# New step orders for all five engines: values one iteration ahead, weights in order of use

### What does this kernel compute?

```python
x = x + tanh(g_xattn) * xattn(layernorm(x), ctx, ctx)      # banded softmax, Wq Wk Wv Wo
nodes = {-1: layernorm(x)}
for c in range(6):
    q = ew[c,0] * (nodes[in_q] @ We[eq] + be[eq])
    k = ew[c,1] * (nodes[in_k] @ We[ek] + be[ek])
    v = ew[c,2] * (nodes[in_v] @ We[ev] + be[ev])
    nodes[c] = act_w[c] * mha(q, k, v, Wq[c], Wk[c], Wv[c], Wo[c]) + q
x = x + tanh(g_ffn) * (layernorm(nodes[5]) * ln_g + ln_b)
```

### Which lines change?

All four engine lists are written anew, and so are the places of the prep steps and the transfer list. What the lists do differently:

- `v/00`, the values of chain 0's next cross stage, moves from between `keys/10` and `M/16` at the end of an iteration to behind `cross_out/11`, near its start; `split/00`, which splits the context that it needs, moves forward with it, on VectorE to just ahead of `normalize/01`. A split now waits until the keys and values of the job before are projected.
- The first round of the cross stage is `S0` with T0 to T3 and the second `S1` with T4 to T7 (before: `S1` first). After the iteration's boundary TensorE does T0, T1 and S1 before `turn/01`, where it did T4, `turn/01`, T5, S0.
- `k/02` moves ahead of `M/10`, and `v/16` from stage 5's part of the list to the place that `v/00` had.
- The rows bo, ln_g, ln_b are fetched behind the other starting loads and have a semaphore of their own; VectorE scales them ahead of its ninth prep step. The node weights are staged in the order of first use, those of nodes 0 and 1 first.

```diff
     "pe": """
-        S1/10 cross_out/01 T4/10 turn/01 T5/10 S0/10 T6/10 k/01 T7/10 qh/01 T0/10 T1/10 T2/10 S0/01 T3/10 M/10 T0/01
-        cross_out/11 v/01 T1/01 k/02 T2/01 turn/11 T3/01 qh/11 k/11 M/01 S0/11 edge/02 node_out/02 k/12 T0/11 qh/02
+        S0/10 cross_out/01 T0/10 T1/10 S1/10 turn/01 T2/10 k/01 T3/10 qh/01 T4/10 T5/10 T6/10 S0/01 T7/10 k/02 M/10
+        T0/01 cross_out/11 v/00 T1/01 v/01 T2/01 turn/11 T3/01 k/11 qh/11 M/01 S0/11 k/12 edge/02 node_out/02 T0/11
...
-        node_out/16 T1/06 qh/16 T2/06 keys/00 T3/06 S0/16 M/06 edge/07 last_out/07 T0/16 turn_back/07 q/00 T1/16
-        S1/00 T2/16 keys/10 T3/16 v/00 M/16 T4/00 turn/10 edge/17 T5/00 S0/00 T6/00 v/10 T7/00 last_out/17 T0/00
-        T1/00 T2/00 turn_back/17 T3/00 q/10 M/00
+        edge/16 T0/06 node_out/16 T1/06 T2/06 qh/16 T3/06 S0/16 M/06 edge/07 last_out/07 T0/16 turn_back/07 T1/16
+        q/00 T2/16 S0/00 v/16 keys/10 T3/16 T0/00 turn/10 M/16 T1/00 S1/00 T2/00 edge/17 T3/00 v/10 T4/00
+        last_out/17 T5/00 T6/00 turn_back/17 T7/00 q/10 M/00
     """,
     "dve": """
-        X4/10 X5/10 X6/10 cross_out/01 D4/10 moments/01 X7/10 D5/10 normalize/01 T4/10 D6/10 T5/10 turn/01 D7/10
+        X0/10 X1/10 X2/10 X3/10 D0/10 D1/10 cross_out/01 T0/10 moments/01 T1/10 D2/10 D3/10 split/00 normalize/01
+        X4/10 X5/10 turn/01 T2/10 D4/10 X6/10 T3/10 X7/10 D5/10 T4/10 D6/10 k/01 T5/10 D7/10 T6/10 X0/01 T7/10 X1/01
...
     "pool": """
-        D4/10 moments/01 D5/10 D6/10 D7/10 D0/10 D1/10 D2/10 D3/10 D0/01 D1/01 D2/01 moments/11 D3/01 D0/11 D1/11
+        D0/10 D1/10 moments/01 D2/10 D3/10 D4/10 D5/10 D6/10 D7/10 D0/01 split/00 D1/01 D2/01 moments/11 D3/01 D0/11
...
+def in_order_of_use():
+    uses = []
+    for st in whole(ORDER["pe"]):
+        if weight_of(st) and weight_of(st) not in uses:
+            uses.append(weight_of(st))
+    return sorted(uses, key=lambda use: use[0] >= 2)
...
-for c in range(NODES):
-    ITEMS += [(c, WQH, WIRES[c]["eq"]), (c, WK, WIRES[c]["ek"]), (c, WV, WIRES[c]["ev"]), (c, WQ, None), (c, WO, None)]
+ITEMS += [(c, w, WIRES[c][EDGE_OF[w]] if w in EDGE_OF else None) for c, w in in_order_of_use()]
...
+            for n in range(4):
+                stage(n)
+            stage(4)
+            load_ctx(0, 1)
+            load_x(0, 1)
             for i, name in enumerate(("bo", "ln_g", "ln_b")):
-                sp.dma_start(rows[:, i, :], on_all(a[name], D)).then_inc(consts_in, 16)
+                sp.dma_start(rows[:, i, :], on_all(a[name], D)).then_inc(rows_in, 16)
...
-            dve.wait_ge(consts_in, 7 * 16)
+            dve.wait_ge(consts_in, 4 * 16)
...
+                if i == ROWS_WITH:
+                    need(rows_in, 3 * 16)
+                    nc.vector.tensor_scalar(rows[:, 0, :], rows[:, 0, :], gates[:, 0:1], None, ALU.mult)
...
                 if st.kind == "split":
                     dve.wait_ge(ctx_loaded[z], 16 * (st.job + 1))
+                    for kind in ("keys", "v"):
+                        if st.job:
+                            need(*at("projected", Step(kind, z, CROSS, 0, st.job - 1)))
```

More of the change, by code:

```diff
@@ L67 @@
     "pe": """
-        S1/10 cross_out/01 T4/10 turn/01 T5/10 S0/10 T6/10 k/01 T7/10 qh/01 T0/10 T1/10 T2/10 S0/01 T3/10 M/10 T0/01
-        cross_out/11 v/01 T1/01 k/02 T2/01 turn/11 T3/01 qh/11 k/11 M/01 S0/11 edge/02 node_out/02 k/12 T0/11 qh/02
-        T1/11 v/11 T2/11 S0/02 T3/11 v/02 M/11 edge/12 T0/02 node_out/12 T1/02 qh/12 k/04 T2/02 S0/12 T3/02 k/03
-        M/02 edge/03 T0/12 node_out/03 T1/12 qh/03 v/12 T2/12 S0/03 T3/12 k/13 M/12 edge/13 T0/03 node_out/13 T1/03
-        qh/13 k/14 T2/03 S0/13 v/03 T3/03 v/04 M/03 T0/13 edge/04 T1/13 node_out/04 T2/13 v/13 T3/13 qh/04 M/13
@@ L73 @@
-        S0/04 v/14 edge/14 node_out/14 T0/04 v/15 T1/04 qh/14 T2/04 S0/14 T3/04 k/06 M/04 edge/05 T0/14 node_out/05
-        k/05 T1/14 qh/05 v/06 T2/14 S0/05 T3/14 k/15 turn/00 M/14 edge/15 T0/05 node_out/15 T1/05 v/05 T2/05 qh/15
-        T3/05 S0/15 M/05 edge/06 node_out/06 T0/15 qh/06 T1/15 v/16 T2/15 S0/06 T3/15 k/16 M/15 edge/16 T0/06
-        node_out/16 T1/06 qh/16 T2/06 keys/00 T3/06 S0/16 M/06 edge/07 last_out/07 T0/16 turn_back/07 q/00 T1/16
-        S1/00 T2/16 keys/10 T3/16 v/00 M/16 T4/00 turn/10 edge/17 T5/00 S0/00 T6/00 v/10 T7/00 last_out/17 T0/00
@@ L78 @@
-        T1/00 T2/00 turn_back/17 T3/00 q/10 M/00
+        S0/10 cross_out/01 T0/10 T1/10 S1/10 turn/01 T2/10 k/01 T3/10 qh/01 T4/10 T5/10 T6/10 S0/01 T7/10 k/02 M/10
+        T0/01 cross_out/11 v/00 T1/01 v/01 T2/01 turn/11 T3/01 k/11 qh/11 M/01 S0/11 k/12 edge/02 node_out/02 T0/11
+        v/11 T1/11 qh/02 T2/11 S0/02 T3/11 v/02 M/11 edge/12 T0/02 node_out/12 T1/02 qh/12 k/04 T2/02 S0/12 T3/02
+        k/03 M/02 edge/03 T0/12 node_out/03 T1/12 v/12 qh/03 v/03 T2/12 S0/03 T3/12 k/13 M/12 edge/13 T0/03
@@ new lines @@
+        node_out/13 T1/03 qh/13 v/13 T2/03 S0/13 T3/03 v/14 M/03 edge/04 T0/13 node_out/04 T1/13 qh/04 v/04 T2/13
+        S0/04 T3/13 k/14 M/13 edge/14 T0/04 node_out/14 T1/04 qh/14 v/15 T2/04 S0/14 T3/04 k/05 M/04 edge/05 T0/14
+        node_out/05 T1/14 qh/05 k/16 T2/14 S0/05 T3/14 k/15 M/14 edge/15 T0/05 node_out/15 v/06 T1/05 qh/15 T2/05
+        v/05 S0/15 turn/00 T3/05 k/06 M/05 edge/06 T0/15 node_out/06 T1/15 qh/06 T2/15 S0/06 T3/15 keys/00 M/15
+        edge/16 T0/06 node_out/16 T1/06 T2/06 qh/16 T3/06 S0/16 M/06 edge/07 last_out/07 T0/16 turn_back/07 T1/16
@@ L79 @@
+        q/00 T2/16 S0/00 v/16 keys/10 T3/16 T0/00 turn/10 M/16 T1/00 S1/00 T2/00 edge/17 T3/00 v/10 T4/00
+        last_out/17 T5/00 T6/00 turn_back/17 T7/00 q/10 M/00
     """,
     "dve": """
-        X4/10 X5/10 X6/10 cross_out/01 D4/10 moments/01 X7/10 D5/10 normalize/01 T4/10 D6/10 T5/10 turn/01 D7/10
-        X0/10 X1/10 T6/10 X2/10 D0/10 k/01 T7/10 D1/10 X3/10 T0/10 D2/10 T1/10 D3/10 T2/10 X0/01 T3/10 X1/01 X2/01
-        D0/01 X3/01 split/00 R/10 D1/01 T0/01 cross_out/11 D2/01 moments/11 D3/01 T1/01 normalize/11 T2/01 k/02
@@ L84 @@
[L84 to L93, removed]
@@ L94 @@
-        normalize/10 D1/16 moments/07 D2/16 T1/16 D3/16 normalize/07 X4/00 T2/16 X5/00 X6/00 D4/00 T3/16 keys/10
-        X7/00 D5/00 D6/00 T4/00 T5/00 D7/00 R/16 turn/10 X0/00 T6/00 X1/00 D0/00 X2/00 T7/00 D1/00 X3/00 T0/00 D2/00
-        T1/00 D3/00 T2/00 T3/00 moments/17 normalize/17 R/00
+        X0/10 X1/10 X2/10 X3/10 D0/10 D1/10 cross_out/01 T0/10 moments/01 T1/10 D2/10 D3/10 split/00 normalize/01
+        X4/10 X5/10 turn/01 T2/10 D4/10 X6/10 T3/10 X7/10 D5/10 T4/10 D6/10 k/01 T5/10 D7/10 T6/10 X0/01 T7/10 X1/01
@@ new lines @@
+        D0/01 k/02 X2/01 X3/01 R/10 D1/01 T0/01 cross_out/11 D2/01 moments/11 D3/01 T1/01 normalize/11 T2/01 turn/11
+        moments/00 T3/01 k/11 X0/11 X1/11 R/01 D0/11 k/12 X2/11 X3/11 D1/11 T0/11 node_out/02 D2/11 T1/11 D3/11
+        T2/11 X0/02 T3/11 X1/02 D0/02 D1/02 X2/02 R/11 T0/02 D2/02 X3/02 node_out/12 T1/02 D3/02 T2/02 X0/12 T3/02
+        X1/12 k/04 D0/12 k/03 X2/12 X3/12 D1/12 R/02 T0/12 D2/12 node_out/03 T1/12 D3/12 T2/12 X0/03 T3/12 X1/03
+        X2/03 D0/03 X3/03 R/12 D1/03 T0/03 D2/03 k/13 node_out/13 D3/03 T1/03 moments/10 T2/03 X0/13 T3/03 X1/13
@@ new lines @@
+        X2/13 D0/13 R/03 D1/13 T0/13 X3/13 node_out/04 D2/13 T1/13 D3/13 T2/13 X0/04 T3/13 X1/04 X2/04 D0/04 D1/04
+        R/13 k/14 D2/04 T0/04 X3/04 node_out/14 T1/04 D3/04 T2/04 X0/14 T3/04 X1/14 k/05 D0/14 normalize/00 X2/14
+        D1/14 R/04 T0/14 X3/14 node_out/05 D2/14 D3/14 T1/14 T2/14 k/16 X0/05 T3/14 X1/05 k/15 split/10 D0/05 X2/05
+        D1/05 R/14 X3/05 normalize/10 T0/05 node_out/15 D2/05 T1/05 T2/05 D3/05 X0/15 T3/05 X1/15 turn/00 D0/15
+        X2/15 X3/15 k/06 D1/15 R/05 T0/15 D2/15 node_out/06 T1/15 D3/15 T2/15 X0/06 T3/15 X1/06 X2/06 D0/06 keys/00
@@ L97 @@
+        D1/06 R/15 T0/06 D2/06 X3/06 T1/06 node_out/16 D3/06 T2/06 T3/06 X0/16 X1/16 X2/16 D0/16 R/06 D1/16 X3/16
+        T0/16 T1/16 D2/16 moments/07 D3/16 T2/16 normalize/07 X0/00 X1/00 D0/00 X2/00 T3/16 D1/00 X3/00 T0/00
+        keys/10 T1/00 D2/00 R/16 D3/00 turn/10 X4/00 T2/00 X5/00 D4/00 T3/00 X6/00 D5/00 X7/00 T4/00 D6/00 T5/00
+        D7/00 T6/00 T7/00 moments/17 normalize/17 R/00
     """,
     "act": """
-        X4/10 X5/10 X6/10 X7/10 turn/01 X0/10 X1/10 X2/10 X3/10 qh/01 X0/01 X1/01 M/10 X2/01 X3/01 v/01 turn/11
@@ L100 @@
[L100 to L104, removed]
@@ L105 @@
-        X3/06 qh/16 M/06 X0/16 X1/16 last_out/07 X2/16 X3/16 q/00 X4/00 X5/00 v/00 X6/00 X7/00 M/16 turn/10 X0/00
-        X1/00 X2/00 X3/00 last_out/17 v/10 q/10 M/00
+        X0/10 X1/10 X2/10 X3/10 turn/01 X4/10 X5/10 X6/10 X7/10 qh/01 X0/01 X1/01 M/10 X2/01 X3/01 v/00 v/01 turn/11
+        qh/11 M/01 X0/11 X1/11 node_out/02 X2/11 X3/11 qh/02 v/11 X0/02 X1/02 M/11 v/02 X2/02 node_out/12 X3/02
+        qh/12 X0/12 X1/12 M/02 X2/12 node_out/03 v/12 X3/12 qh/03 v/03 X0/03 X1/03 M/12 X2/03 node_out/13 X3/03
@@ new lines @@
+        qh/13 v/13 X0/13 X1/13 M/03 X2/13 v/14 node_out/04 X3/13 qh/04 v/04 X0/04 X1/04 M/13 X2/04 node_out/14 X3/04
```

(65 more changed lines are left out.)

### What does the profiler show before the change?

One profiled execution on the slowest core, in us unless ns is written; L12 is line 12 of the kernel. 1 busy time (PEld: TensorE's weight loads), 2 busy tenths in 40 slices (PEclk: granted clock), 3 DMA queues, 4 the chain that ended last, 5 costly groups with the idle time before them and its releaser, 6 DMA issues.

```text
span 1651.0 us, 44941 instructions
## 1 busy us (share of the span) xinstructions
PE 1490.9 (90%) x17376; PEld 1347.5 (82%) x17376; DVE 1126.9 (68%) x2598; ACT 1092.9 (66%) x4968; POOL 665.7 (40%) x647
## 2 busy tenths in 40 slices
PE   5899999799988999889997999889998999979996
PEld 4688888689877898789986898768987889868985
DVE  5665667766677676766676666776677766776664
ACT  3666677567765676666776677657776677766774
POOL 2332244434453344533444334443445334353333
PEclk9999999999999999999998999999999999999998
DMA  6423433034311423123321343213341233212310
GB/s 186 166 72 141 140 117 108 22 103 129 120 58 56 128 79 122 52 82 106 116 85 39 97 138 93 85 46 106 102 135 52 59 116 112 82 40 91 108 60 14
DMA packets 54851, 155.49 MB, mean 94 GB/s; under 512 B 6384, under 2 KB 15216, under 8 KB 54640
## 3 DMA queue, kind: packets, MB, share of 16 engines
q1 hardware_dynamic: 54640, 152.63, 29.0%
HBM read 132.68 MB, written 19.92 MB: 92 GB/s over the span
## 4 chain that ended last, share of the span: by engine, by line
PE 73%; DVE 11%; ACT 9%; issue 4%; POOL 2%; DMA 0%; SPq 0%; POOLq 0%; ACTq 0%; DVEq 0%
PE ps_proj L883 21%; PE ps_turn L1048 12%; PE ps_proj L889 10%; PE ps_score L1038 9%; PE ps_out L1065 7%; PE ps_proj L898 6%; ACT probs L703 5%; DVE neg_max L852 3%; PE ps_proj L903 3%; DVE probs_t L864 3%; PE ps_score L1028 2%; PE ps_proj L913 2%; DVE normed_x L828 1%; ACT qh_t L657 1%; ACT node_t L657 1%
## 5 line engine op out<-in xcount | busy, mean ns | idle before, releaser
L622 POOL TENSOR_TENSOR probs<-probs,inv_sum 128x512 f32<-128x512 f32 x512 | 531.9, 1041 | 928.2 <-DVE inv_sum L857 927.8
L703 ACT ACTIVATE probs<-ps_score,neg_max 128x128 f32<-128x128 f32 x2048 | 723.4, 397 | 246.5 <-DVE neg_max L852 244.8
L703 ACT ACTIVATION_READ_ACCUMULATOR probs<-ps_score,neg_max 128x1 f32 x2048 | 487.1, 238 | 0.0
L864 DVE COPY probs_t<-ps_turn 128x512 f32<-128x512 f32 x512 | 349.5, 683 | 177.4 <-PE ps_turn L1048 176.1
L852 DVE TENSOR_REDUCE neg_max<-ps_score 128x4 f32<-128x512 f32 x512 | 337.1, 679 | 97.7 <-PE ps_score L1038 97.1
L1048 PE MATMUL ps_turn<-ident,probs 128*128 128x128 f32 x2048 | 325.1, 282 | 73.1 <-POOL probs L622 36.2
L1048 PEld LDWEIGHTS ps_turn<-ident,probs 128*128 128x128 f32 x2048 | 231.1, 143 | 115.7 <-POOL probs L622 92.3
L883 PE MATMUL ps_proj<-node_t,w_in 128*128 128x256 f32 x1536 | 227.8, 290 | 19.7 <-ACT node_t L657 15.6
L883 PEld LDWEIGHTS ps_proj<-node_t,w_in 128*128 128x128 f32 x1536 | 195.9, 189 | 32.2 <-issue 22.1
L1038 PEld LDWEIGHTS ps_score<-k_t,qh_t 32*128 32x128 f32 x4096 | 133.0, 195 | 39.2 <-issue 39.2
L1038 PE MATMUL ps_score<-k_t,qh_t 32*128 32x128 f32 x4096 | 157.2, 292 | 6.8 <-ACT qh_t L657 6.7
(11 more groups left out here) (110 smaller groups left out, 1868.1 us busy)
## 6 DMA issues: line engine op xcount, KB each, us to landing
w_in<-w_in_dram SPq DMA_DIRECT2D x126, 512.0 KB, 3.8
w_out<-w_out_dram SPq DMA_DIRECT2D x84, 512.0 KB, 4.2
w_in_dram<-w_in SPq DMA_DIRECT2D x18, 512.0 KB, 4.6
w_out_dram<-w_out SPq DMA_DIRECT2D x12, 512.0 KB, 4.7
ctx_t<-ctx_t_dram SPq DMA_DIRECT2D x16, 256.0 KB, 4.4
x_in<-x_dram SPq DMA_DIRECT2D x16, 256.0 KB, 2.9
out_dram<-result SPq DMA_DIRECT2D x16, 256.0 KB, 2.2
probs_t<-we_t_dram SPq DMA_DIRECT2D x13, 256.0 KB, 4.8
```

The lines of the kernel that those rows point to most:

```text
L622: nc.gpsimd.tensor_tensor(p, p, bcast(inv_sum[:, u % 4, :], G, SEQ), ALU.mult).then_inc(signal["scaled"], 1)
L703: last = nc.scalar.activation(probs[:, u % PROBS, i, :], ps_score[j][:, i * SEQ:(i + 1) * SEQ], ACT.Exp, bias=neg_max[:, u % 4, i:i + 1], ...
L864: nc.vector.tensor_copy(probs_t[z][:, st.part].rearrange("p i q -> p (i q)"), ps_turn[number(st) % TURN_BANKS][:]).then_inc(signal["pt_rea ...
```

### How long did it take before?

| what | value |
|---|---|
| median of three runs | 1651.18 us (1650.13 to 1653.77) |
| profiled execution: its own time, span | 1653.04 us, 1651.0 us |
| PE (matmul) busy | 1490.9 us, 90% |
| DVE (VectorE) busy | 1126.9 us, 68% |
| ACT (ScalarE) busy | 1092.9 us, 66% |
| POOL (GpSimd) busy | 665.7 us, 40% |
| PE's share of the chain that ended last | 73% |
| first matmul starts at | 16.45 us |

### What was expected?

The prediction took TensorE, busy for 90% of the span, to bound the kernel. From 1651 us it took 17 us, 16 for filled boundary waits and 1 for the start, giving 1634 us, range 1608 to 1660 us.

### Faster or slower?

Change in run time: -0.37%.

| | before | after |
|---|---|---|
| median, 20 runs each | 1653.26 us (1649.4 to 1654.57) | 1646.35 us (1644.33 to 1650.33) |
| ratio, 95% interval | | 0.9963 [0.9956, 0.997] |
| profiled span | 1651.0 us | 1646.4 us |

What follows compares the result with a forecast made beforehand.

Steps and rivals of the forecast that it cites:

- each wait that is filled is time saved: At the iteration boundary: filling TensorE's waits, with v/00 and k/02 as filler, saves near 2 us an iteration, 16 us in eight.
- the small term: At the start: fetching the rows later brings VectorE's first work forward by 2 us, counted as 1 us after bandwidth loss.
- The moved values: At the iteration's beginning: v/00 covers the shorter of the two waits for normed_x, 0.7 us.
- The values of stage 6 in the vacated place: At the boundary's end: v/16, put in the place of v/00, is neutral there.
- the second transpose of the boundary: At the boundary: T1, now directly behind T0, may wait for about 1 us.
- The other side: split/00 ahead of normalize/01, turn/01 behind S1: chain 0's projections 2 us later each iteration, about 1667 us; slower chance 0.25.

### Why was the prediction right in direction and wrong in size?

**The main cause of the gain is the start.** The prediction counted 1 us for fetching the rows bo, ln_g and ln_b later: VectorE was to begin 2 us earlier, and the bandwidth of the other loads to take part of that back. With the new starting loads alone put into the old kernel it took 4.3 us less (0.9976, interval 0.9968 to 0.9985); with the old loads put back into the changed kernel the gain was gone (1.0009 of the time before). This term was mis-sized: the profile before had VectorE idle for 8.07 us until the last of the three rows landed, ahead of all other preparation, and that transfer alone made 6.53 us of the chain of waits. In the changed kernel VectorE began 6.65 us earlier, TensorE 4.1 us (12.33 for 16.45 us), and chain 1's first cross mix came 5.3 us earlier.

Two things in the new loads did this, and they were not tried apart. In the kernel before, the last of the four constants that VectorE needs first, b_cross, was issued at 6.43 us and landed 3.1 us later, near 9.5 us. So some 4.9 of the 6.65 us are an estimate for the rows, and the rest is for the constants, which are now issued ahead of the staged weights. The Trainium skill, page "DMA: Bandwidth & Descriptors", section "Queues, rings and completion order", says that an issuing engine has one ring on each DMA engine, where descriptors are consumed in ring order, though transfers need not complete in that order. The trace agrees as far as it goes: in the kernel before, the three rows, 128 KB each and issued 0.47 us apart, landed 3.5, 4.8 and 6.5 us after their issue.

**The step that failed is "each wait that is filled is time saved".** It was to bring 16 of the 17 us, so that the direction came out right is owed to the small term. The prediction said that TensorE bounds the kernel, that its waits at the boundary of an iteration sum to 9.7 us, and that work moved into them, two projections above all, saves near 2 us an iteration, 16 us in eight. The waits were covered as named, in part, and the periods didn't shrink: six of them took 1167.1 us before and 1171.1 us after. The stretch around the cross stages (from the mix of chain 0's last node stage to that of its first) took 71.3 us in the kernel before, 71.1 us in the changed one, 71.5 us with the values `v/00` alone moved in the kernel before and 71.6 us with `k/02` moved as well, although TensorE waits for more than 10 us in it. So the amount of TensorE's work doesn't set that length: twelve more matmuls cost it 0.2 us at an equal clock (71.50 for 71.29 us at 0.95), though a lower clock does lengthen it (73.64 us at 0.93). A projection taken from one wait uncovers it: when the values of chain 0 left their old place, a wait of 0.84 us ahead of the mix stood there instead.

Nor are all of these waits for softmax, as the prediction had it. The largest part, 4.8 of 10.8 us, are transposes that wait until VectorE has copied the unit before out of the one bank that they share; 2.8 us are for units that GpSimd has yet to normalize. A second bank for the transposes was not tried, and which link of the chain sets the 71 us was not isolated.

**Three smaller steps.** The moved values were to cover the 0.7 us wait of the second chain's transpose. That failed by counting: as many projections stand ahead of it as before, one in and one out, and the wait is still 0.7 us. The values of stage 6 in the vacated place were to be neutral. The stretch around the cross stages did take their twelve matmuls in for 0.2 us at an equal clock, but the rest of the iteration, freed of them, went from 123.07 to 123.61 us instead of falling by the 1.5 us or so that a projection takes (in the timeline of before one that starts at 519.16 us makes way for the next step at 520.67 us). Half of this gap of 2 us is in its waits, which grew from 3.7 to 4.7 us, 0.9 us of it between two transposes that now stand side by side. The other half is in TensorE's busy time, which fell by 0.5 us only (119.03 to 118.50); why is open. That the second transpose of the boundary, now directly behind the first, would wait for about 1 us was right (0.88 us).

**The other side.** The prediction's way to a slower kernel was that the split and the second round of scores delay chain 0's projections by 2 us. This did not come. The transpose ahead of them, `turn/01`, started 14.4 us behind the start of chain 0's cross mix where it had started after 10.3 us, but it lost its 1.7 us wait, and the first projection behind it came after 15.9 us, where it had come after 16.4 us.

Of the profiled gain of 4.6 us, the start is 5.3, the first iteration 2.2 and the last part 1.1 us, and the six iterations between give 4.0 us back. What of the first iteration's 2.2 us is the order of the weights was not tried.

### What carries over to other kernels?

Before you pay for a filled wait, ask whether the stretch around it has a length of its own: if the engine waits there for the same chain again and again, filler only moves the wait. Taking the filler from a place at which the engine hardly waits was no sure gain here either: the one projection that came from there left 123.6 us where there had been 123.1. At a start, list what the first instruction of each engine waits for, and move every constant that isn't needed yet behind the loads that are. An experiment that hits its expected number still has to be read: compare stretches at an equal clock before calling a theory confirmed. And look at what a wait is for: a transpose that waits for its one bank is not waiting for softmax.

### What did the runs show of the hardware?

The granted clock moved the cross part (the stretch around the cross stages) by more than the filler did. Cross parts of one and the same list took 71.05 us at a mean clock of 0.98, 71.50 us at 0.95 and 73.64 us at 0.93, with the same matmuls (704 or 705 records). TensorE drops to the lower of its two levels (1.2 of 2.4 GHz, 0.50 in the rows) among the waits at the boundary. In the kernel before, the rows of one boundary show it (columns as in the stretches above); a wait of 2.20 us had ended at 494.64 us, and the next, of 1.69 us, at 496.98 us:

```profile
494.00:495.70 1.70, 0.66 (x4) 0.42 (x4) 1.48 (x8) 1.70 (x12) 1.54 (x3) 1.00 0.45 151
495.80:502.40 6.60, 5.42 (x44) 4.56 (x44) 3.19 (x7) 2.11 (x11) 2.73 (x3) 0.50 0.11 37
502.60:510.00 7.40, 5.57 (x47) 4.97 (x44) 5.96 (x13) 6.42 (x34) 3.43 (x4) 1.00 0.00 0
```

It comes back sooner or later, and at some boundaries it drops a second time: with one projection moved back behind chain 1's mix, four of seven cross parts were of the long kind, which made most of the 8.9 us that this version lost. The Trainium skill, page "TensorE: Matmul & The Clock Gate", part "HAM oscillation — how this bites in real kernels", describes a kernel that pays for such drops again and again; this trace agrees, with a drop at every boundary. The mean clock of the whole went from 0.978 to 0.985 with the change, and the periods of the changed kernel were no shorter for it.
